# A transformer block with routed experts on one core: plane loads of the tail moved ahead of a wait, TensorE's share of the planes, and the place of every second row scatter

## The chip, the core and the metric

The kernel runs on one core of a Trainium2 chip, in float32 throughout, as one program. The metric is the device time of that core in microseconds (us). The engines are TensorE (PE, with its weight loads PEld), VectorE (DVE), ScalarE (ACT), GpSimd (POOL) and SyncE (SP); each has its own stream of instructions, and they wait for each other by semaphores. In this kernel SP issues the loads, ACT the stores of the output, and POOL the indirect writes of rows to memory.

## What the kernel computes

One adaLN block on x of shape (4, 1024, 256): a linear attention with rotary embedding and a depthwise convolution, and then a layer of 32 experts, of which each token takes 6. What the change touches is the second half:

```python
h = _layernorm(x, axis=-1) * (1 + cb) + sb
...
_, top_idx = jax.lax.top_k(corrected, TOP_K)              # 6 of 32 experts for each of 4096 tokens
...
hmid = jax.nn.silu(gate) * up
y = jnp.einsum('tei,ehi->teh', hmid, down_proj)
out = jnp.einsum('teh,te->th', y, combine) + shared_out   # the weighted sum of six expert outputs, and a shared expert
...
x = x + gb * out
```

## The kernel before

After the attention, each token's row has been scattered to the areas of its experts in a table in memory (`rows`), so that the experts' work is a list of 224 blocks (`BLOCKS`) of 128 rows that belong to one expert each. The list has a length that always suffices, and the blocks at its end can be empty.

**The block loop** takes two blocks per step `p` (`DUO`, 112 steps). SP loads the rows of a block (line 470), PE transposes them (`turn_blocks`, line 1308), ACT copies the expert's weights (line 894) and the transposed rows (line 877) to where PE reads them, PE does gate and up (line 1320), ACT the silu (line 885), DVE the product with up (`middle`, line 1818, which counts up `s_hm`), PE the down projection (`down`, line 1335, which counts up `s_y`), and DVE multiplies the result by the tokens' weights (`weigh`, line 1842, two instructions, one per block, each counting up `s_yc`). Then POOL writes each block's 128 output rows to `outs` by an indirect DMA, called a put here (line 647). `outs` has six planes: plane k holds each token's k-th expert's output. PE runs ahead: in step p it does `gate_up(p)`, `turn_blocks(p + 2)`, `down(p - 2)`; DVE does `weigh(p - 2)` and then `middle(p)`; ACT does the copies of p + 2 and then the silu of p. In the first 96 blocks POOL also writes one row scatter of the last batch (line 541) after every third put. The order on every engine is the order of the Python loops: nothing else schedules. POOL's loop is:

```python
for j in range(BLOCKS):
    pool.wait_ge(s_yc, j + 1)
    nc.gpsimd.indirect_dma_start(outs, ...).then_inc(s_put[u], 16)
```

**The tail** adds, for each of eight parts of 512 tokens (the order is `TAIL`), the six planes of `outs`, multiplies by the gate and adds the sum to `x2`. SP loads the planes (`load_planes`, line 521), each 512 KB, into one of four buffers `fin[n % FIN]`, which lie over the weights of the experts 0 to 30. Three parts are loaded as soon as the puts of all filled blocks have landed (`written`); then SP waits for all puts (line 529) and for `s_y`, and loads the others, each after the part four places before it is done (`s_res`). Which planes PE adds (multiplying them by the identity into PSUM, `sum_planes`, line 1413) and which DVE adds (`add_planes`, line 1890) is the table `BY_PE`. DVE closes a part with three instructions (`close`, lines 1896 to 1899), and ACT stores it (`put_out`, line 921). One part (index `BEFORE`, 5) still lacks its shared expert: gate and up on PE (line 964), the silu on ACT (line 666), the product on DVE (line 1514), and its down projection is added by PE onto the planes' sum (`shared_down_onto`, line 1002). It stands fourth in `TAIL`.

## Time and profile before

| | us |
|---|---|
| three timed runs: median (lowest to highest) | 893.98 (886.1 to 897.25) |
| the profiled execution | 888.17 |
| its span | 885.5 |
| mean granted TensorE clock | 0.935 |

All rows below are of the profiled execution. Its own time is 2.67 us over its span, and it lies 5.81 us under the median of the timed runs. Times in a row of the timeline count from the start of the span: first the start, then the duration of the group (or from the first start to the last end), the engine, the line and the operation with what it writes and reads, the number of instructions, and in brackets how long the engine was idle before it and what ended that. A releaser called "remote" is one that the profile can't tell. "issue" is time in which an engine waited for nothing that the profile shows. The tail begins at about 818 us.

### The profile page before, as it was taken

How to read it: one execution, taken by the hardware profiler on the slowest of the kernel's cores; microseconds unless marked ns; L12 is line 12 of the kernel's file. 1: busy time of each engine (PE TensorE's matmuls, PEld its weight loads, DVE VectorE, ACT ScalarE, POOL GpSimd, SP SyncE). 2: the span in 40 equal slices, each digit the busy share in tenths (PEclk: the TensorE clock that was granted, in tenths of full speed). 3: DMA queues.
4: the chain of work that ended last, by engine and by line, in shares of the span. 5: the costliest groups of instructions: out<-in, count | busy, mean ns of one | idle time of the engine just before them, and what ended most of it. 6: DMA issues, size and time to landing. Idle time of an engine off the chain costs nothing.

```text
span 885.5 us, 13266 instructions
## 1 busy us (share of the span) xinstructions
PE 787.2 (89%) x4302; PEld 612.8 (69%) x4302; DVE 475.0 (54%) x1207; ACT 397.7 (45%) x943; POOL 411.7 (46%) x420
## 2 busy tenths in 40 slices
PE   5999999989988889679789899989999999999963
PEld 4575576576657547348678798888988898998431
DVE  3595698686765634233433343434544444445996
ACT  5366657744552362015445345435555655554000
POOL 0000000675764666726566655655565655666100
PEclk9996999996997995889999799999999999999987
DMA  9400010242237783536566565655575565559696
GB/s 329 150 9 0 1 48 8 97 160 89 119 152 246 276 344 121 210 112 199 167 203 202 203 205 195 206 197 168 171 214 186 159 195 180 181 189 364 252 413 235
DMA packets 82604, 158.43 MB, mean 179 GB/s; under 512 B 14430, under 2 KB 55523, under 8 KB 82280
## 3 DMA queue, kind: packets, MB, share of 16 engines
q1 hardware_dynamic: 58344, 96.74, 33.3%
q0 software_dynamic: 19968, 56.67, 16.2%
q10 hardware_dynamic: 4224, 4.19, 1.4%
q8 instruction: 34, 0.56, 0.3%
q14 instruction: 34, 0.28, 0.1%
HBM read 88.15 MB, written 73.57 MB: 183 GB/s over the span
## 4 chain that ended last, share of the span: by engine, by line
PE 60%; ACT 12%; DVE 10%; another core or an unknown queue 7%; issue 7%; DMA 3%; SPq 2%; ACTq 1%; DVEq 0%
PE ps_wide L1320 11%; PE ps_wide L1335 7%; PE ps_kv L1320 6%; PE ps_wide L1089 5%; PE ps_narrow L1308 4%; PE ps_wide L964 3%; ACT arena L894 3%; PE ps_kv L993 3%; ACT arena L877 2%; PE ps_wide L1111 2%; DMA arena<-expert_outs 2%; PE ps_wide L1256 2%; PE ps_kv L1111 2%; PE ps_narrow L1102 2%
## 5 line engine op out<-in xcount | busy, mean ns | idle before, releaser
L541 POOL DMA_INDIRECT expert_rows<-arena,slot_i x192 | 193.2, 1006 | 254.9 <-DVE arena L1638 152.1
L647 POOL DMA_INDIRECT expert_outs<-arena,meta x224 | 218.3, 975 | 157.5 <-DVE arena L1842 106.4
L894 ACT COPY arena<-arena 128x512 f32 x224 | 127.3, 618 | 188.5 <-remote 130.1
L1842 DVE TENSOR_SCALAR arena<-ps_wide,meta 128x256 f32<-128x256 f32 x224 | 97.9, 479 | 170.1 <-remote 115.7
L1320 PE MATMUL ps_wide<-arena 128*128 128x128 f32 x1200 | 156.5, 281 | 19.8 <-issue 11.8
L1320 PEld LDWEIGHTS ps_wide<-arena 128*128 128x128 f32 x1200 | 148.2, 195 | 33.4 <-issue 16.5
L1335 PE MATMUL ps_wide<-arena 128*128 x448 | 117.4, 386 | 0.9 <-issue 0.9
L1335 PEld LDWEIGHTS ps_wide<-arena 128*128 128x128 f32 x448 | 78.0, 194 | 8.3 <-issue 2.1
L1320 PE MATMUL ps_kv<-arena 128*128 128x128 f32 x592 | 74.5, 278 | 6.8 <-ACT arena L877 3.4
L1320 PEld LDWEIGHTS ps_kv<-arena 128*128 128x128 f32 x592 | 71.9, 193 | 11.9 <-ACT arena L877 7.1
L1089 PE MATMUL ps_wide<-arena 128*128 128x512 f32 x168 | 76.0, 601 | 2.8 <-DVE arena L1532 2.8
L1308 PE MATMUL ps_narrow<-cst,arena 128*128 128x128 f32 x448 | 68.9, 277 | 0.6 <-issue 0.6
L877 ACT COPY arena<-ps_narrow 128x512 f32<-128x512 f32 x112 | 65.3, 583 | 6.9 <-PE ps_narrow L1308 6.9
L1089 PEld LDWEIGHTS ps_wide<-arena 128*128 128x128 f32 x168 | 31.6, 192 | 39.9 <-issue 39.5
L1308 PEld LDWEIGHTS ps_narrow<-cst,arena 128*128 128x128 f32 x448 | 54.1, 144 | 1.3 <-issue 1.0
L1818 DVE TENSOR_TENSOR arena<-arena,ps_wide 128x256 f32<-128x256 f32 x75 | 31.4, 419 | 39.3 <-ACT arena L885 28.4
L964 PE MATMUL ps_wide<-arena 128*128 128x512 f32 x80 | 38.0, 624 | 5.4 <-issue 5.4
L1644 DVE SCALAR_TENSOR_TENSOR arena<-arena 128x1024 f32<-128x1024 f32 x32 | 39.6, 1280 | 0.2
L1831 DVE TENSOR_SCALAR meta<-arena 128x2 uint32 x224 | 31.2, 186 | 10.9 <-issue 10.6
L1413 PE MATMUL ps_kv<-arena,cst 128*128 128x512 f32 x44 | 23.7, 694 | 13.2 <-DMA arena<-expert_outs 13.2
L707 ACT ACTIVATE arena<-x,arena 128x256 f32<-128x256 f32 x56 | 28.3, 595 | 9.8 <-DVE arena L1456 7.1
L885 ACT ACTIVATE arena<-ps_wide 128x256 f32<-128x256 f32 x75 | 29.4, 392 | 6.9 <-remote 4.0
(235 smaller groups left out, 1062.5 us busy)
## 6 DMA issues: line engine op xcount, KB each, us to landing
arena<-expert_rows SPq DMA_DIRECT2D x224, 160.0 KB, 3.8
arena<-expert_outs SPq DMA_DIRECT2D x48, 512.0 KB, 16.5
arena<-w_experts SPq DMA_DIRECT2D x32, 384.0 KB
expert_rows<-pad_row SPq DMA_DIRECT2D x33, 160.0 KB
out<-x ACTq DMA_DIRECT2D x8, 512.0 KB, 10.0
expert_outs<-arena,meta POOLq DMA_INDIRECT x224
x<-x SPq DMA_DIRECT2D x3, 1024.0 KB, 11.1
h_cols<-arena SPq DMA_DIRECT2D x6, 512.0 KB
```

The source lines that it names most:

```text
L541: nc.gpsimd.indirect_dma_start(rows, bass.IndirectOffsetOnAxis(ap=slots_i[b % 2][:, t, k:k + 1], axis=0), hrows[b % 2][:, t, :], None, bou ...
L647: nc.gpsimd.indirect_dma_start(outs, bass.IndirectOffsetOnAxis(ap=meta_i[:, j % METAS, 1:2], axis=0), yb[j % OUTS], None, bounds_check=las ...
L877: nc.scalar.copy(xbt[:, p % 2, :], ps_narrow[:, p % 2]).then_inc(s_xbc, 1)
L894: last = nc.scalar.copy(wgu[:, j % 4:j % 4 + 1, :], wall[:, bass.ds(expert[j], 1), 0:DOWN])
L964: last = mm(ps_wide[:, slot, m], w[:, c, m * P:(m + 1) * P], shared_cols[i][c], start=(c == 0), stop=(c == C - 1))
L1089: last = mm(ps_wide[:, slot, m], w[:, c, m * P:(m + 1) * P], rhs[:, c, hf * HALF:(hf + 1) * HALF], start=(c == 0), stop=(c == C - 1))
L1111: last = mm(out_banks(hf)[:, i // 2, (i % 2) * D:(i % 2 + 1) * D], num[:, hf, c, i * P:(i + 1) * P], wo_g[:, c, :], start=(c == 0), stop=( ...
L1308: last = nc.tensor.transpose(ps_narrow[:, p % 2, (i * C + c) * P:(i * C + c + 1) * P], rows_in[:, u, c * P:(c + 1) * P], ident)
L1320: last = mm(bank[:, (half * DUO + i) * P:(half * DUO + i + 1) * P], wgu[:, (p * DUO + i) % 4, first:first + I], xbt[:, p % 2, (i * C + c) ...
L1335: last = mm(ps_wide[:, 1, p % 2, i * D:(i + 1) * D], hid[:, p % 2, i * P:(i + 1) * P], wall[:, bass.ds(expert[j], 1), DOWN:DOWN + D], star ...
L1644: last = v.scalar_tensor_tensor(lepe[:, c], vt[:, c, j:j + S], lw[:, c, j:j + 1], lepe[:, c], ALU.mult, ALU.add)
L1842: v.tensor_scalar(yb[j % OUTS], ps_wide[:, 1, p % 2, j % DUO * D:(j % DUO + 1) * D], meta[:, j % METAS, 0:1], None, ALU.mult).then_inc(s_y ...
```

## The change

Three things change. First, SP loads five planes (0 to 4) of the fourth part ahead of its wait for all puts, and the sixth after it (`SOONER`); the buffer's places for the five lie still below the last expert's weights. Second, `BY_PE` gives PE three planes in six parts (places 1, 3, 4, 5, 6, 7) and two in places 0 and 2, where it had three in places 3, 5 and 7; the part with the shared expert goes from the fourth place to the last in `TAIL`; its gate and up stand ahead of the fifth part on PE, its silu ahead of the fourth store on ACT, and its product in the fifth part on DVE. Third, the put of every second block waits for the `middle` of two steps later (`s_hm`) in place of its own `weigh`. Two declarations change places beside that: a small tensor in memory is declared ahead of `outs`, and an overlay in the on-chip memory is written in another order with the same addresses.

```diff
-BY_PE = [[3, 4, 5] if n in (3, 5, 7) else [4, 5] for n in range(8)]
+BY_PE = [[4, 5] if n in (0, 2) else [3, 4, 5] for n in range(8)]
...
-TAIL = [0, 1, 2, LAST[0], 3, 4] + AMONG
+TAIL = [0, 1, 2, 3, 4] + AMONG + LAST
+SHARED_AT = 4
...
-CLEAR = FIN - 1
+CLEAR, SOONER = FIN - 1, TOPK - 1
...
             for u in range(UNROLL):
                 sp.wait_ge(s_put[u], written[u])
             for n in range(CLEAR):
-                load_planes(n)
+                load_planes(n, BY_PE[n] + BY_DVE[n])
+            load_planes(CLEAR, [k for k in BY_PE[CLEAR] + BY_DVE[CLEAR] if k < SOONER])
             for u in range(UNROLL):
                 sp.wait_ge(s_put[u], 16 * ROUNDS // LAPS)
             sp.wait_ge(s_y, DUOS)
-            for n in range(CLEAR, PARTS):
-                load_planes(n)
+            load_planes(CLEAR, [k for k in BY_PE[CLEAR] + BY_DVE[CLEAR] if k >= SOONER])
+            for n in range(FIN, PARTS):
+                load_planes(n, BY_PE[n] + BY_DVE[n])
...
             for j in range(BLOCKS):
                 u = j % UNROLL
-                pool.wait_ge(s_yc, j + 1)
+                if j % DUO and j // DUO + 2 < DUOS:
+                    pool.wait_ge(s_hm, j // DUO + 3)
+                else:
+                    pool.wait_ge(s_yc, j + 1)
...
-            shared_silu(LAST[0])
             for n in range(PARTS):
+                if n == SHARED_AT - 1:
+                    shared_silu(LAST[0])
                 put_out(n)
...
             pe.wait_ge(s_yc, BLOCKS)
-            shared_gate_up(LAST[0])
             for n in range(1, PARTS):
+                if n == SHARED_AT:
+                    shared_gate_up(LAST[0])
                 sum_planes(n)
...
-            add_planes(0)
-            close(0)
-            add_planes(1)
-            shared_mid(LAST[0])
-            close(1)
-            for n in range(2, PARTS):
+            for n in range(PARTS):
                 add_planes(n)
+                if n == SHARED_AT:
+                    shared_mid(LAST[0])
                 close(n)
```

On PE, these are the last rows of the program before, from the first part's planes on (line 1413 sums planes, 964 is the shared gate and up, 1002 its down projection; x4 is two planes, x6 three):

```order
L1413 MATMUL ps_narrow<-arena,cst 128x512 x4
L964 MATMUL ps_wide<-arena 128x512 x8
L1413 MATMUL ps_kv<-arena,cst 128x512 x4
L1413 MATMUL ps_narrow<-arena,cst 128x512 x4
L1413 MATMUL ps_kv<-arena,cst 128x512 x6
L1002 MATMUL ps_kv<-arena 128x256 x8
L1413 MATMUL ps_narrow<-arena,cst 128x512 x4
L1413 MATMUL ps_kv<-arena,cst 128x512 x6
L1413 MATMUL ps_narrow<-arena,cst 128x512 x4
L1413 MATMUL ps_kv<-arena,cst 128x512 x6
```
And after the change (the same three are now lines 1420, 971 and 1009):

```order
L1420 MATMUL ps_narrow<-arena,cst 128x512 x4
L1420 MATMUL ps_kv<-arena,cst 128x512 x6
L1420 MATMUL ps_narrow<-arena,cst 128x512 x4
L1420 MATMUL ps_kv<-arena,cst 128x512 x6
L971 MATMUL ps_wide<-arena 128x512 x8
L1420 MATMUL ps_narrow<-arena,cst 128x512 x6
L1420 MATMUL ps_kv<-arena,cst 128x512 x6
L1420 MATMUL ps_narrow<-arena,cst 128x512 x6
L1420 MATMUL ps_kv<-arena,cst 128x512 x6
L1009 MATMUL ps_kv<-arena 128x256 x8
```
The eight matmuls of the shared down projection have moved from the middle to the very end, and the shared gate and up from the second place to the fifth.

On SP, the end before, from the loads ahead of the wait on (line 521 loads a plane; `s_outputs_put` are the puts, `s_result` a closed part):

```order
L521 DMA arena<-expert_outs 128x1024 x17
L521 DMA arena<-expert_outs 128x1024 [waits s_outputs_put9,s_outputs_put8,s_outputs_put10,s_outputs_put7,s_outputs_put11,s_outputs_put6,s_outputs_put12,s_outputs_put5,s_outputs_put13,s_outputs_put4,s_outputs_put14,s_outputs_put3,s_outpu
L521 DMA arena<-expert_outs 128x1024 x5
L521 DMA arena<-expert_outs 128x1024 [waits s_result]
L521 DMA arena<-expert_outs 128x1024 x5
```
And after (line 522):

```order
L522 DMA arena<-expert_outs 128x1024 x22
L522 DMA arena<-expert_outs 128x1024 [waits s_outputs_put9,s_outputs_put8,s_outputs_put10,s_outputs_put7,s_outputs_put11,s_outputs_put6,s_outputs_put12,s_outputs_put5,s_outputs_put13,s_outputs_put4,s_outputs_put14,s_outputs_put3,s_outpu
L522 DMA arena<-expert_outs 128x1024 [waits s_result]
L522 DMA arena<-expert_outs 128x1024 x5
L522 DMA arena<-expert_outs 128x1024 [waits s_result]
```
Five loads have moved ahead of the wait for the puts, so that 23 stand there in place of 18, and behind it one load stands ahead of the first wait for a closed part in place of six.

On POOL, the last scatters and puts before (line 647 is a put, 541 a row scatter):

```order
L541 DMA expert_rows<-arena,slot_i 139392x320
L647 DMA expert_outs<-arena,meta 24576x256 [waits s_down_weighted] x3
L541 DMA expert_rows<-arena,slot_i 139392x320
L647 DMA expert_outs<-arena,meta 24576x256 [waits s_down_weighted] x128
L85 UNCONDITIONAL_BRANCH
```
And the same place after (lines 653 and 544):

```order
L544 DMA expert_rows<-arena,slot_i 139392x320
L653 DMA expert_outs<-arena,meta 24576x256 [waits s_mid]
L653 DMA expert_outs<-arena,meta 24576x256 [waits s_down_weighted]
L653 DMA expert_outs<-arena,meta 24576x256 [waits s_mid]
L544 DMA expert_rows<-arena,slot_i 139392x320
L653 DMA expert_outs<-arena,meta 24576x256 [waits s_down_weighted]
L653 DMA expert_outs<-arena,meta 24576x256 [waits s_mid]
```
No instruction has moved, but every second put now waits for `s_mid`, which is the `middle` of two steps later.

## Rows read from the trace of the kernel before

**Rows 1.** The page's costliest groups: count, busy us, mean ns, idle before it and releaser.

```profile
L647 POOL DMA_INDIRECT expert_outs<-arena,meta x224 | 218.3, 975 | 157.5 <-DVE arena L1842 106.4
...
L894 ACT COPY arena<-arena 128x512 f32 x224 | 127.3, 618 | 188.5 <-remote 130.1
...
L1320 PE MATMUL ps_wide<-arena 128*128 128x128 f32 x1200 | 156.5, 281 | 19.8 <-issue 11.8
...
L1320 PE MATMUL ps_kv<-arena 128*128 128x128 f32 x592 | 74.5, 278 | 6.8 <-ACT arena L877 3.4
```
**Rows 2.** Timeline, one pair of steps late in the block loop.

```profile
782.32 1.03 PE L1335 MATMUL ps_wide<-arena 128*128 x4
...
782.89 0.98 POOL L647 DMA_INDIRECT expert_outs<-arena,meta  x1 [0.30 <-issue]
...
784.91 0.88 DVE L1842 TENSOR_SCALAR arena<-ps_wide,meta 128x256 f32<-128x256 f32 x2 [2.28 <-remote]
...
784.93 1.14 ACT L894 COPY arena<-arena 128x512 f32 x2 [2.91 <-remote]
...
785.67 0.97 POOL L647 DMA_INDIRECT expert_outs<-arena,meta  x1 [1.80 <-DVE arena L1842]
...
786.61 2.05 PE L1320 MATMUL ps_wide<-arena 128*128 128x128 f32 x16 [0.18 <-ACT arena L877]
...
786.88 0.42 DVE L1818 TENSOR_TENSOR arena<-arena,ps_kv 128x256 f32<-128x256 f32 x1 [1.09 <-ACT arena L885]
...
786.94 0.98 POOL L647 DMA_INDIRECT expert_outs<-arena,meta  x1 [0.30 <-issue]
...
789.51 0.97 POOL L647 DMA_INDIRECT expert_outs<-arena,meta  x1 [0.30 <-issue]
...
791.49 0.88 DVE L1842 TENSOR_SCALAR arena<-ps_wide,meta 128x256 f32<-128x256 f32 x2 [1.75 <-remote]
```
**Rows 3.** Timeline, the first and last put of a run of six.

```profile
739.46 0.97 POOL L647 DMA_INDIRECT expert_outs<-arena,meta  x1 [1.72 <-DVE arena L1842]
...
745.86 0.97 POOL L647 DMA_INDIRECT expert_outs<-arena,meta  x1 [0.30 <-issue]
...
748.26 0.88 DVE L1842 TENSOR_SCALAR arena<-ps_wide,meta 128x256 f32<-128x256 f32 x2 [4.59 <-remote]
```
**Rows 4.** What SP's queue waited for from 700 us on: total, times, longest.

```profile
SPq L529 <- DMA expert_outs<-arena,meta: 16.1, 2, 15.9
```
**Rows 5.** Busy time by stretch; the last three columns are granted clock, DMA share, GB/s.

```profile
815.00:822.00 7.00, 6.47 (x18) 3.31 (x18) 5.69 (x9) 0.00 (x0) 5.25 (x6) 1.00 0.41 148
...
822.00:830.00 8.00, 8.00 (x21) 3.46 (x20) 7.79 (x8) 1.02 (x1) 1.95 (x2) 1.00 0.44 120
...
842.00:853.00 11.00, 5.04 (x12) 2.21 (x12) 10.73 (x9) 0.00 (x0) 0.00 (x0) 0.78 1.04 414
...
870.00:874.00 4.00, 3.56 (x5) 1.53 (x6) 3.21 (x3) 0.00 (x0) 0.00 (x0) 0.50 0.89 356
```
**Rows 6.** Timeline of the tail.

```profile
818.40 3.73 DVE L1890 TENSOR_TENSOR arena<-arena 128x1024 f32<-128x1024 f32 x3
...
825.61 32.39 SPq L521 DMA_DIRECT2D arena<-expert_outs  x30
...
833.86 5.31 PE L1413 MATMUL ps_kv<-arena,cst 128*128 128x512 f32 x12
...
839.01 3.62 PE L1002 MATMUL ps_kv<-arena 128*128 128x256 f32 x16
...
852.02 6.86 PE L1413 MATMUL ps_kv<-arena,cst 128*128 128x512 f32 x12 [5.96 <-DMA arena<-expert_outs]
...
870.44 7.88 PE L1413 MATMUL ps_kv<-arena,cst 128*128 128x512 f32 x12 [7.19 <-DMA arena<-expert_outs]
...
874.62 2.48 DVE L1890 TENSOR_TENSOR arena<-arena 128x1024 f32<-128x1024 f32 x2 [1.34 <-DMA arena<-expert_outs]
...
878.43 1.22 DVE L1896 TENSOR_TENSOR arena<-arena,ps_kv 128x1024 f32<-128x1024 f32 x1 [1.33 <-PE ps_kv L1413]
...
880.94 1.22 DVE L1899 TENSOR_TENSOR x<-x,arena 128x1024 f32<-128x1024 f32 x1
```

More of the change, by code:

```diff
@@ L155, in adaln_block_kernel @@
         fin = [[take(PART, D) for _ in range(TOPK)] for _ in range(FIN)]
[L156 removed]
+        assert at[0] <= wall_end and (CLEAR * TOPK + SOONER) * PART * D <= (E - 1) * WCOLS
         at[0] = 0
@@ L513, in _, with load_planes @@
                 load_blocks(g, False)
-            def load_planes(n):
+            def load_planes(n, planes):
                 if n >= FIN:
@@ L519, in load_planes @@
                 first = ORDER[TAIL[n]] * PART * P
-                for k in BY_PE[n] + BY_DVE[n]:
+                for k in planes:
                     sp.dma_start(fin[n % FIN][k], outs[k * T + first:k * T + first + PART * P, :].rearrange(
```

7 lines of the change are left out of this document (3 added, 4 removed).

## The prediction

> **What bounds the kernel now.** I read the page's costliest groups first, then the timeline of the block loop, then the end: SP's waits, the busy time by stretch and the timeline of the tail.
>
> In the block loop PE is the engine with the least idle time: ahead of the gate and up matmuls it idles 19.8 + 6.8 us in all, of which 11.8 us are "issue", so that some 14.8 us are waits for ACT's copies [rows 1]. ACT and DVE idle far more, and most of it ends by "remote" (130.1 us for ACT's weight copy, [rows 1]). The reader is to see in [rows 2] what stands behind that. PE's down projection is over at 782.32 + 1.03 = 783.35, but DVE and ACT, which wait for PE's results, go on at 784.91 and 784.93, together, 1.56 us later. What does end just before is POOL's run of puts: the last began at 782.89, 2.02 us earlier. In the next pair the last put begins at 789.51, and DVE goes on at 791.49, 1.98 us later. So two steps make one cycle of 791.49 - 784.91 = 6.58 us: DVE and ACT are let go, run two steps in a rush, POOL issues four puts 1.28 us apart (785.67 to 789.51), and what PE signals meanwhile is seen only after them. In a run of six puts (739.46 to 745.86) DVE goes on 2.40 us after the last began [rows 3]. First put + 1.45 us for each put of the run gives 779.05 + 5.8 = 784.85 (the run of four ahead of 784.91 begins three times 1.28 us before 782.89), 785.67 + 5.8 = 791.47 and 739.46 + 8.7 = 748.16, each within 0.1 us of the row. I take this as the rule of this kernel: a put holds PE's signals for 1.45 us, a run adds up because POOL issues faster than that, and a gap of over 1.45 us starts a new run. PE loses little by it, since it is two steps ahead: 0.18 us of idle ahead of its next gate and up [rows 2].
>
> In the tail, SP's wait for the last puts takes 15.9 us [rows 4]. While it lasts the DMA engines run empty: their share is 0.41 and 0.44 from 815 to 830, and 1.04 at 414 GB/s once the rest of the loads is out [rows 5]. Those 30 loads go out from 825.61 [rows 6]; the last part's PE planes are there at 870.44, its DVE planes at 874.62, and PE and DVE both waited for them. The end is then: PE's 12 matmuls (7.88 us, at a granted clock of 0.50 at their start, the lower of the two levels, after 7.19 us without work), the close from 878.43 to 882.16 (3.73 us), and the store up to 885.5 (3.4 us) [rows 5, 6].
>
> **The change part by part.**
>
> *Five loads ahead of the wait.* Five planes are 2.62 MB, 6.4 us at the 414 GB/s of [rows 5]. The room for them, counted as unused DMA share, is (1.04 - 0.41) x 7 us up to 822 and (1.04 - 0.44) x 3.6 us up to 825.6: 6.6 us. They just fit. SP's queue is moved past nothing else that is due: it stood in the wait. Behind the wait 25 loads are left. Before, the 27 up to the last part's PE planes took 870.44 - 825.61 = 44.8 us, 1.66 us each with the stores between them, and all 30 took 49.0 us, 1.63 each. So the last part's PE planes, now loads 20 to 22 behind the wait, land at 825.6 + 22 x 1.66 = 862.1, and the last DVE plane at 825.6 + 25 x 1.63 = 866.4. SP still waits for a closed part ahead of each later group, but that comes early: by DVE's pace below, at 832, 840 and 846, when the DMA engines still have queued loads.
>
> The last puts now share the engines with these loads until about 825, so the wait itself may end later. No row shows such a put; I bound it by nothing and by a load's 1.66 us, and take 0.5, near the lower end, because the room above just suffices. The Trainium skill's page "DMA: Bandwidth & Descriptors" (section "Queues, rings and completion order") says that a DMA engine goes round the queues that have work, one packet each; by it the put does share, and the sum would take the upper end, 1.66 us. No row tells the two apart.
>
> *Three planes on PE in six parts, the shared part last.* DVE adds a plane in 3.73 / 3 = 1.24 us [rows 6] and closes a part in 3.73. From 818.4 it now has two parts of 7.5 us (three adds), six of 6.2 (two adds), and the shared product (1.2): seven parts end at 818.4 + 2 x 7.5 + 5 x 6.2 + 1.2 = 865.6, just when the last planes land; two adds more, and DVE would be ready to close at 868.9. PE's three planes are 12 matmuls in the trace, which counts each twice: 5.31 us when PE has worked on, 6.86 after 5.96 us of idle time, 7.88 after 7.19 [rows 6]. For the first seven parts this lies beside DVE's work. In the last part it does not: the planes land at 862.1, PE has idled about 3.5 us by then, and behind the 12 there now stand the 16 of the shared down projection, 3.62 us at full clock [rows 6]. I take 6.86, the row with the nearest idle time: 862.1 + 6.9 + 3.6 = 872.6. The bounds are 5.31 + 3.62 (871.0) and 7.88 + 3.62 x 7.88 / 5.31 = 13.3 (875.4). PE, not DVE, is late next. The close and the store follow: 872.6 + 3.73 + 3.4 = 879.7, against 885.5. The tail gains 5.8 us (3.0 to 7.4), less 0.5 for the wait: 5.3. The gate and up (7 us on PE), the silu and the product of the shared part are beside the third to fifth part, where PE and ACT have room.
>
> *Every second put in mid-step.* The second put of a step waited for its own weigh and for POOL; now it waits for the product of two steps later. In [rows 2] that product ends at 786.88 + 0.42 = 787.30, and with the 0.3 us that POOL took behind DVE's first weigh (784.91 + 0.44 to 785.67) the put moves from 786.94 to about 787.6, and the two behind it to 788.9 and 790.2. Queued behind the waiting put on POOL are the next step's puts and, in the first 96 blocks, a scatter after each third put; DVE waits for a put only 14 blocks later, which is long enough. The gap to the first put is now 1.9 us, over 1.45, so the run starts anew at 787.6 with three puts: held to the end, PE's signals come at 787.6 + 3 x 1.45 = 791.95, 0.46 us later than now. But let go after the second put of that run, at 787.6 + 2.9 = 790.5, they would come 1 us earlier, and PE's 0.18 us of idle time would go. The bounds over the loop: 14.8 us gained, all of PE's waits for ACT [rows 1]; and 0.46 us x 28 pairs in the later half and as much in 24 pairs of the first 48 steps (the middle steps have the extra work of the units, which covers it), 24 us lost. I take the row that I have, the pair of [rows 2], and let half of 28 pairs lose 0.46 and half gain 0.18: 14 x 0.28 = 4 us lost.
>
> The other two declarations cost nothing that a row shows.
>
> *Sum*, against the profiled execution's own 888.17: - 5.8 + 0.5 + 4 = - 1.3, 886.9. That execution lies 5.8 under the median of the timed runs; the four times shown have a mean of 891.4, 3.2 above it. I add this: 890.
>
> **The rivals.**
>
> *The hold is broken.* If spacing the puts lets PE's signals through in every step, PE never waits for ACT: 14.8 us go, and the tail's 5.3: 868.1, with the 3.2 us 871. For it: the gap of 1.9 us exceeds 1.45. Against: the third and fourth put still follow at 1.28, and the signals of [rows 2] fall beside these.
>
> *The hold grows, and the kernel is slower.* One mechanism, in the loop: the last put of each pair comes 0.46 us later and everything waits for it, in the 52 pairs counted above: 24 lost, 5.3 gained, 906.9, with the 3.2 us 910. It decides from 0.1 us per pair on, where it eats the tail's gain. For it: in all three runs of [rows 2, 3] the release follows the end of the run. Against: PE is two steps ahead, and part of 0.46 us is covered in steps where PE is late for other reasons.
>
> *The tail's gain is lost at its end.* PE's last part stays at the lower clock all through: 12 matmuls in 2 x 5.31 and 16 in 2 x 3.62 us make 17.9, the close begins at 880.0, and the span ends at 887.1, 1.6 later than before. With the loop's 4 us and the 0.5: 894, with the 3.2 us 897. For it: 0.50 at 870 to 874 [rows 5]. Against: the 7.88 us there are already less than 10.6, so the clock rose within them. The Trainium skill's page "TensorE: Matmul & The Clock Gate" (section "What's actually happening") calls the slow level the default that work releases; by it the 16 behind the 12 run at the full level, and the sum stays at 3.62.
>
> **How the numbers follow.** My forecast 0.5, the hold broken 0.22, the hold grown 0.13, the tail's gain lost 0.15. About 2% (18 us) is what a measurement of this kernel can tell from no change, as its three runs lie 1.2% apart. Faster by over that is only a broken hold with most of its gain: 0.16. Slower by over that is the grown hold at its full price: 0.1. Within: 0.74. The range is 871 to 907: from the broken hold to just under the grown one, whose full price needs every pair.
>
> **What would show it.** In the changed trace: 23 loads ahead of SP's wait, and the DMA share from 815 to 826 (relative to the loop's end) near 1; the last part's PE planes some 8 us earlier after the wait; the 12 and 16 matmuls on the chain at the end, and 5 to 6 us less from the end of the loop to the end of the span. In the loop, the gap between the first and second put of a pair grows to about 1.9 us; a pair takes 6.6 to 7.0 us if I am right, 6.2 if the hold is broken. I am wrong if PE's waits for ACT's copies fall to near nothing, or if the loop is longer by over 10 us.

## The result, and the profile after

| | before | after |
|---|---|---|
| median of the timed runs, us (lowest to highest) | 889.99 (882.46 to 897.25, 10 runs) | 898.17 (890.21 to 902.6, 10 runs) |
| the profiled execution, its span | 888.17, 885.5 | 894.18, 892.3 |
| up to DVE's first add of the tail | 818.4 | 830.6 |
| of it the block loop, from step 0's first matmul on | 419.7 | 435.4 |
| tail, from DVE's first add to the end of the span | 67.1 | 61.7 |

The ratio is 1.0103, with a 95% interval of 1.0057 to 1.0148: the changed kernel is about 1% slower, where the forecast was a small gain on the profiled execution. All ratios here are of executions in the faster of the two states that this chip shows, so they can differ from ratios of the medians. The two halves of the change did opposite things. The tail is 5.4 us shorter (forecast: 5.3). The loop ends 12.2 us later (forecast: 4). Counted from its own start it is 15.7 us longer, because step 0 began 3.5 us earlier in the changed kernel's execution. These are PE's rows of step 0 in the timelines, before and after:

```profile
398.72 2.05 PE L1320 MATMUL ps_wide<-arena 128*128 128x128 f32 x16 [0.24 <-ACT arena L877]
```

```profile
395.25 1.94 PE L1327 MATMUL ps_wide<-arena 128*128 128x128 f32 x15 [0.24 <-ACT arena L883]
```

No edit in this document changes the work ahead of step 0, and yet step 0 begins at 383.3 to 400.8 us in the 19 profiled executions. So the end of the loop in a single execution says less than the length of the loop does.

**The loop.** Groups on the page of the changed kernel's profile, columns as in [rows 1]:

```profile
L653 POOL DMA_INDIRECT expert_outs<-arena,meta x224 | 218.1, 974 | 173.4 <-DVE arena L1850 91.7
L900 ACT COPY arena<-arena 128x512 f32 x224 | 127.4, 617 | 213.6 <-remote 126.4
...
L1327 PE MATMUL ps_wide<-arena 128*128 128x128 f32 x1200 | 156.0, 279 | 28.4 <-issue 14.8
...
L1327 PE MATMUL ps_kv<-arena 128*128 128x128 f32 x592 | 75.2, 277 | 4.8 <-issue 4.7
```

Against [rows 1], POOL's idle time ahead of its puts goes from 157.5 to 173.4 us and ACT's ahead of its copies from 188.5 to 213.6; PE's ahead of gate and up goes from 26.6 to 33.2, only 6.6 of the 15.7 us. The rest doesn't stand as idle time on PE's rows (some matmuls come out longer), so totals don't show the mechanism. The timeline of three steps late in the loop does, beside [rows 2]:

```profile
765.66 0.88 DVE L1850 TENSOR_SCALAR arena<-ps_wide,meta 128x256 f32<-128x256 f32 x2 [3.22 <-remote]
...
766.42 0.97 POOL L653 DMA_INDIRECT expert_outs<-arena,meta  x1 [2.05 <-DVE arena L1850]
...
768.11 0.87 DVE L1850 TENSOR_SCALAR arena<-ps_wide,meta 128x256 f32<-128x256 f32 x2
768.33 0.97 POOL L653 DMA_INDIRECT expert_outs<-arena,meta  x1 [0.93 <-DVE arena L1826]
...
769.61 0.98 POOL L653 DMA_INDIRECT expert_outs<-arena,meta  x1 [0.30 <-issue]
769.69 1.03 PE L1342 MATMUL ps_wide<-arena 128*128 x4
...
770.76 0.88 DVE L1850 TENSOR_SCALAR arena<-ps_wide,meta 128x256 f32<-128x256 f32 x2 [0.76 <-issue]
...
770.89 0.97 POOL L653 DMA_INDIRECT expert_outs<-arena,meta  x1 [0.30 <-issue]
...
772.17 0.98 POOL L653 DMA_INDIRECT expert_outs<-arena,meta  x1 [0.30 <-issue]
...
772.34 0.60 PE L1315 MATMUL ps_narrow<-cst,arena 128*128 128x128 f32 x4
...
772.78 1.03 PE L1342 MATMUL ps_wide<-arena 128*128 x4
...
773.45 0.98 POOL L653 DMA_INDIRECT expert_outs<-arena,meta  x1 [0.30 <-issue]
...
775.71 0.88 DVE L1850 TENSOR_SCALAR arena<-ps_wide,meta 128x256 f32<-128x256 f32 x2 [1.90 <-remote]
...
775.74 1.14 ACT L900 COPY arena<-arena 128x512 f32 x2 [3.04 <-remote]
```

The first put, at 766.42, stands alone, as the change wants: the next comes 1.91 us later, behind the product (L1826). But that next one opens a run of five, 1.28 us apart, from 768.33 to 773.45. Early in it PE's signals still pass: the down projection is over at 769.69 + 1.03 = 770.72, and DVE weighs at 770.76. What PE ends later, the transposes at 772.94 and the down projection at 773.81, ACT and DVE see only at 775.74 and 775.71, 2.26 us after the last put began; 768.33 + 5 x 1.45 = 775.58. Before, a cycle was two steps and one run of four in 6.58 us, 3.29 a step. Now it is three steps and 1 + 5 puts in 775.71 - 765.66 = 10.05 us, 3.35 a step. The cycle ahead of this one, up to 765.66, has the same six puts in the same places. Not every cycle is like it: counted by puts less than 1.34 us apart, the later 54 steps have ten runs of five and seven of four, where the kernel before has 22 runs of four and none of five.

**The tail.** Busy time by stretch, to be read beside [rows 5] (in order the stretch, PE, PEld, DVE, ACT and POOL with their counts, then as there):

```profile
827.00:835.00 8.00, 7.47 (x23) 3.97 (x22) 7.08 (x11) 0.38 (x1) 6.17 (x7) 1.00 1.03 388
835.00:839.00 4.00, 4.00 (x10) 1.71 (x9) 3.93 (x4) 0.00 (x0) 1.20 (x2) 1.00 0.63 228
876.00:880.00 4.00, 3.78 (x9) 1.82 (x10) 3.67 (x3) 0.00 (x0) 0.00 (x0) 1.00 1.05 408
```

The timeline of the tail, beside [rows 6]:

```profile
830.60 3.74 DVE L1898 TENSOR_TENSOR arena<-arena 128x1024 f32<-128x1024 f32 x3
...
835.53 0.97 POOL L653 DMA_INDIRECT expert_outs<-arena,meta  x1 [0.30 <-issue]
...
876.22 5.39 PE L1420 MATMUL ps_kv<-arena,cst 128*128 128x512 f32 x12 [2.27 <-DMA arena<-expert_outs]
...
881.45 3.62 PE L1009 MATMUL ps_kv<-arena 128*128 128x256 f32 x16
...
885.17 1.22 DVE L1904 TENSOR_TENSOR arena<-arena,ps_kv 128x1024 f32<-128x1024 f32 x1 [1.83 <-PE ps_kv L1009]
```

The timeline of SP's queue, from the load with which it goes on:

```profile
839.86 0.82 SPq L522 DMA_DIRECT2D arena<-expert_outs  x2
```

The DMA share before the end of SP's wait is 1.03 and then 0.63, where it was 0.41 and 0.44: the 23 loads are out. SP's queue goes on at 839.86 (at 825.61 before). From there the last part's PE planes take 876.22 - 839.86 = 36.4 us, against 44.8. The granted clock is 1.00 at 876 to 880, where it was 0.50 at the corresponding place; PE had idled 2.27 us there, not 7.19. PE's 12 and 16 matmuls, the close and the store follow one another to the end of the span at 892.3.

### The profile page after: what moved, and what is told of

Same layout as the page of the kernel before. It is cut to its first block, busy times and chain, and to the rows that moved or that the text cites. A ratio compares the mean times of both kernels' runs of the same rounds, so it can differ in the third digit from the quotient of the medians.

```text
span 892.3 us, 13287 instructions
## 1 busy us (share of the span) xinstructions
PE 778.4 (87%) x4314; PEld 605.6 (68%) x4314; DVE 470.5 (53%) x1204; ACT 397.8 (45%) x943; POOL 413.0 (46%) x420
## 4 chain that ended last, share of the span: by engine, by line
PE 57%; DVE 11%; another core or an unknown queue 10%; ACT 9%; issue 7%; DMA 3%; SPq 1%; ACTq 1%; DVEq 0%
PE ps_wide L1327 13%; PE ps_wide L1342 7%; PE ps_kv L1327 6%; PE ps_narrow L1315 5%; PE ps_wide L1096 5%; ACT arena L900 2%; DMA arena<-expert_outs 2%; PE ps_wide L1118 2%; PE ps_wide L1089 2%; PE ps_kv L1118 2%; ACT arena L883 2%; PE ps_kv L1000 2%; PE ps_wide L1263 1%; PE ps_narrow L1109 1%
## 5 line engine op out<-in xcount | busy, mean ns | idle before, releaser
L653 POOL DMA_INDIRECT expert_outs<-arena,meta x224 | 218.1, 974 | 173.4 <-DVE arena L1850 91.7
L900 ACT COPY arena<-arena 128x512 f32 x224 | 127.4, 617 | 213.6 <-remote 126.4
L1327 PE MATMUL ps_wide<-arena 128*128 128x128 f32 x1200 | 156.0, 279 | 28.4 <-issue 14.8
L1327 PEld LDWEIGHTS ps_kv<-arena 128*128 128x128 f32 x592 | 72.8, 193 | 8.9 <-issue 6.4
L1096 PE MATMUL ps_wide<-arena 128*128 128x512 f32 x168 | 75.8, 599 | 2.8 <-DVE arena L1540 2.8
L1826 DVE TENSOR_TENSOR arena<-arena,ps_wide 128x256 f32<-128x256 f32 x75 | 31.4, 419 | 42.0 <-ACT arena L891 31.9
L971 PE MATMUL ps_wide<-arena 128*128 128x512 f32 x80 | 35.8, 596 | 0.9 <-issue 0.9
L1000 PE MATMUL ps_kv<-arena 128*128 128x256 f32 x80 | 24.8, 479 | 12.5 <-DVE arena L1522 12.5
L1000 PEld LDWEIGHTS ps_kv<-arena 128*128 128x128 f32 x80 | 19.5, 250 | 19.2 <-DVE arena L1522 15.0
```

Of the source, the lines that this page charges most:

```text
L653: nc.gpsimd.indirect_dma_start(outs, bass.IndirectOffsetOnAxis(ap=meta_i[:, j % METAS, 1:2], axis=0), yb[j % OUTS], None, bounds_check=las ...
L900: last = nc.scalar.copy(wgu[:, j % 4:j % 4 + 1, :], wall[:, bass.ds(expert[j], 1), 0:DOWN])
L971: last = mm(ps_wide[:, slot, m], w[:, c, m * P:(m + 1) * P], shared_cols[i][c], start=(c == 0), stop=(c == C - 1))
L1000: last = mm(ps_kv[:, t // 2, (t % 2) * D:(t % 2 + 1) * D], mid[i][:, c, t * P:(t + 1) * P], wsd[:, c, :], start=(c == 0), stop=(c == C - 1))
L1096: last = mm(ps_wide[:, slot, m], w[:, c, m * P:(m + 1) * P], rhs[:, c, hf * HALF:(hf + 1) * HALF], start=(c == 0), stop=(c == C - 1))
L1327: last = mm(bank[:, (half * DUO + i) * P:(half * DUO + i + 1) * P], wgu[:, (p * DUO + i) % 4, first:first + I], xbt[:, p % 2, (i * C + c) ...
```

## The experiments

All stage times below are of one profiled execution each: the first 48 steps from the first weight load of step 0's gate and up to that of step 48's, the later 54 from step 56's to step 110's, the tail as above. The executions profiled of e6 and e7 took 11.4 and 3.9 us more than their medians (926.6 and 883.38). "Delay" in the expectations is the time from the end of a group of PE's transposes or down matmuls to the count-up of its semaphore. Ratios are to the kernel before, with 95% intervals.

| kernel | ratio | first 48 | later 54 | tail |
|---|---|---|---|---|
| before | 1 | 200.2 | 177.7 | 67.1 |
| after | 1.0103 (1.0057 to 1.0148) | 209.0 | 182.1 | 61.7 |
| e1, tail alone | 0.9916 (0.9878 to 0.9954) | 198.2 | 176.0 | 62.1 |
| e2, puts alone | 1.0131 (1.0082 to 1.0179) | 206.0 | 180.7 | 66.6 |
| e7, tail, mid-step puts in the later half | 1.0043 (0.9987 to 1.0100) | 203.2 | 180.3 | 63.4 |
| e8, tail, mid-step puts in the first half | 1.0045 (0.9975 to 1.0115) | 206.2 | 176.7 | 63.7 |
| e17, tail without the five early loads | 0.9996 (0.9946 to 1.0046) | 200.5 | 175.9 | 66.6 |
| e4, no puts in the later half | 0.9835 (0.9778 to 0.9893) | 201.7 | 167.1 | 60.8 |
| e16, later puts from ACT's queue | 0.9875 (0.9799 to 0.9951) | 202.3 | 167.8 | 66.5 |
| e3, one memset, puts 1.36 apart | 1.0036 (0.9999 to 1.0073) | 204.1 | 180.5 | 68.7 |
| e5, two memsets and waits, 1.85 apart | 1.0427 (1.0352 to 1.0502) | 199.5 | 174.3 | 82.8 |
| e6, three memsets and waits, 2.0 or more apart | 1.0569 (1.0485 to 1.0653) | 202.4 | 187.8 | 84.4 |
| e9, tail, 1.40 apart in the later half | 1.0062 (1.0013 to 1.0110) | 202.5 | 180.4 | 67.2 |
| e10, tail, 1.40 in the whole loop | 1.0081 (1.0033 to 1.0129) | 204.7 | 183.6 | 63.0 |
| e11, tail, 1.50 in the later half | 1.0087 (1.0046 to 1.0128) | 200.9 | 181.9 | 64.0 |
| e12, tail, 1.50 in the whole loop | 0.9979 (0.9936 to 1.0021) | 197.3 | 178.2 | 64.8 |
| e13, tail, pairs with 1.74 behind them | 1.0107 (1.0046 to 1.0167) | 197.0 | 183.6 | 63.5 |
| e14, the same in the whole loop | 1.0122 (1.0059 to 1.0185) | 207.6 | 186.4 | 64.5 |
| e15, tail, pairs with 1.60 behind them | 1.0057 (1.0016 to 1.0099) | 199.5 | 185.2 | 65.7 |

### The two parts of the change, apart

e1 is the changed kernel with the old wait of the puts, e2 the kernel before with the new one:

```diff
-                if j % DUO and j // DUO + 2 < DUOS:
-                    pool.wait_ge(s_hm, j // DUO + 3)
-                else:
-                    pool.wait_ge(s_yc, j + 1)
+                pool.wait_ge(s_yc, j + 1)
```

> The changed kernel with the puts as before: each put waits for its own weigh, so only the tail differs from the kernel before. Theory A (the loop's 12.2 us are the mid-step puts' doing): the loop ends as before, the tail keeps its 5.4 us: 884.5 us, a ratio of 0.994 (0.991 to 0.997). Rival B (the loop is longer for another reason in the change, as the declarations moved in memory or the tail's new code, or by chance of that one execution): the loop's end stays late, and the time is near the changed kernel's, 898, ratio 1.01; by chance alone between the two.

> The kernel before with the mid-step puts alone, its tail untouched. Theory A: the loop is longer by about 12 to 13 us, and nothing is given back: 903 us, ratio 1.014 (1.010 to 1.018), slower than the changed kernel. Rival B (the puts are not the cause): 890, ratio 1.00.

Both fell as theory A has it: 0.9916 and 1.0131, each within its range. In times of that session (before: 881.7) the tail gains 7.4 us and the mid-step puts cost 11.6. Together that would be 4.2 us slower, and the whole change measured 9.2 (1.0103). The difference of 5 us is within what the three intervals leave open, so the cost of the puts is known as about 11 to 16 us: the loop itself, from step 0 on, is 10.8 us longer than before in e2, 15.7 in the changed kernel, and 1.4 shorter in e1. e1 beats both kernels, and no other run did better with all the work in it. The start of its tail (DVE's first add and the last put):

```profile
810.03 3.73 DVE L1895 TENSOR_TENSOR arena<-arena 128x1024 f32<-128x1024 f32 x3
...
814.95 0.97 POOL L650 DMA_INDIRECT expert_outs<-arena,meta  x1 [0.30 <-issue]
```

SP's queue there goes on, behind the wait for the last puts, at:

```profile
820.00 0.79 SPq L522 DMA_DIRECT2D arena<-expert_outs  x2
```

The puts of e2 over three of its steps (the timeline of POOL) show the changed kernel's cycle again, one put, then five up to 762.23, then one:

```profile
755.23 0.97 POOL L650 DMA_INDIRECT expert_outs<-arena,meta  x1 [1.97 <-DVE arena L1845]
757.13 0.97 POOL L650 DMA_INDIRECT expert_outs<-arena,meta  x1 [0.93 <-DVE arena L1821]
...
762.23 0.97 POOL L650 DMA_INDIRECT expert_outs<-arena,meta  x1 [0.30 <-issue]
765.12 0.97 POOL L650 DMA_INDIRECT expert_outs<-arena,meta  x1 [1.91 <-DVE arena L1845]
```

e7 and e8 restrict the new wait to one half, by `j >= FULL and` or `j < FULL and` ahead of its condition (`FULL` is 112).

> The changed kernel with the mid-step puts in the later 112 blocks alone. By the traces so far, the mid-step put costs the later 54 steps 4.4 to 4.7 us (182.1 and 180.7 against 177.7 and 176.0), because a put set apart leaves a run of five behind it in every three steps in place of runs of four in every two. Theory A: the first 48 steps stay at 198 to 202 us, the later 54 take 180 to 182: 6.5 gained in the tail, 4.6 lost: ratio 0.998 (0.994 to 1.002). Rival E (the loss is in the scatter stage, and the later steps only follow): the later 54 steps take 176 to 178, ratio 0.992.

> The changed kernel with the mid-step puts in the first 112 blocks alone, where scatters go between them. Theory A: the first 48 steps take 205 to 209 us against 198 to 200, the later 54 stay at 176 to 178; 6.5 gained in the tail, 6 to 9 lost: ratio 1.001 (0.997 to 1.005). Rival (the early difference is the chance of single executions, whose first 48 steps lie between 198 and 204 without any change there): 198 to 204 us, ratio 0.993.

By the stages theory A holds in the half with the new wait: with the mid-step puts the later 54 steps take 182.1, 180.7 and 180.3 us, without them (before, e1, e8, e17) 175.9 to 177.7, so 4.5 us in the mean; the first 48 take 209.0, 206.0 and 206.2, against 197.0 to 204.1 in the thirteen kernels whose first half has the old wait and no memsets, with a mean of 200.9, so 6.2 us. The times themselves (1.0043 and 1.0045) are each higher than these stages give, e7's also higher than theory A's range, and with intervals 0.011 and 0.014 wide they can't divide the loss between the halves. In e7, too, the first 48 steps took 203.2 us, over the 198 to 202 expected.

e17 takes the early loads out of the tail of e1 (`SOONER = 0`):

> The new tail alone, without the five loads ahead of the wait for the last puts: three planes on PE in six parts and the shared part last stay. By the prediction's working the last part's PE planes then are loads 25 to 27 behind the wait again and land 44.8 us after it, as before, and PE needs 12 + 16 matmuls (6.9 to 7.9 and 3.6 us) behind them, where it needed 12: the tail is 3 to 4 us longer than before in place of 5 shorter: ratio 1.004 (1.000 to 1.008) against 0.992 for the whole tail. If the planes moved to PE are what counts: 0.992 to 0.996.

The time is that of the kernel before, 0.9996, and the tail 66.6: without the five loads ahead of the wait the tail's gain is gone (4.5 us of e1's 5.0). What is left to the planes moved to PE, about 0.5, is less than the 2.0 us by which the tails of e1, e7, e8 and the changed kernel differ among each other. The loss of 3 to 4 us that I expected didn't come, as the row of PE's last planes in its timeline shows:

```profile
866.21 5.39 PE L1417 MATMUL ps_kv<-arena,cst 128*128 128x512 f32 x12 [1.93 <-DMA arena<-expert_outs]
```

SP's wait ends at 821.61 in that trace, so the planes are there 866.21 - 821.61 = 44.6 us behind it, as expected. But PE's 12 matmuls then take 5.39 us in place of 7.88: PE had idled 1.93 us before them, not 7.19 [rows 6]. SP's wait also ended 5.9 us after DVE's first add in this execution, in place of 7.2.

### What holds PE's signals

e4 leaves the puts of the later 112 blocks out:

```diff
+                if j >= FULL:
+                    nc.gpsimd.memset(spare_p[:], 0.0).then_inc(s_spare, 1)
+                    pool.wait_ge(s_spare, j - FULL + 2)
+                    continue
                 nc.gpsimd.indirect_dma_start(outs, ...
```

> The kernel before without the puts of the later 112 blocks: GpSimd only signals with a small memset in their place, the rows of expert_outs of these blocks aren't written, and the planes at the end are loaded, at the same size, from x. PE's, DVE's and ACT's work is unchanged. Theory A (the puts on GpSimd are what holds PE's signals): DVE and ACT go on within 0.1 to 0.4 us of the down projection's end, a pair falls to PE's own 6.18 us, the later half gains 28 x 0.4 = 11 us, and SP's wait for the last puts ends with the loop, some 5 us more: 874, ratio 0.982. Rival D (the delay is of PE's signals by themselves, or of the engines that wait, and the puts only fall beside it): DVE and ACT still go on 1.5 us late every second step, a pair stays at 6.6, and only the wait at the end gains: 885, ratio 0.994.

Theory A: 167.1 us for 54 steps, 3.09 a step, PE's own pace. e16 keeps the bytes and changes the queue:

```diff
+                for j in range(max(q * DUO, FULL), (q + 1) * DUO):
+                    act.wait_ge(s_yc, j + 1)
...
+                    act.dma_start(outs[(j - FULL) * P:(j - FULL + 1) * P, :], yb[j % OUTS]).then_inc(late_put(j)[0], 16)
```

> The kernel before with the puts of the later 112 blocks issued by ScalarE's DMA queue in place of GpSimd, each as one plain DMA of the same 128 rows of 1 KB to fixed rows of expert_outs (so not to the rows that the routing names), one step later than its weigh; the planes at the end are loaded, at the same size, from x. Theory A' (GpSimd's issuing of a put is the hold): as without late puts, signals on time (mean delay under 0.2 us), the later 54 steps 167 to 169 us. Rival I (the writes themselves are the hold): mean delay near 1 us and 174 to 178 us. ACT's own cost of issuing is at most 0.1 to 0.2 us a step beside 0.9 us in which it is idle.

167.8 us, 3.11 a step. The timeline of e16 (L1357 is the down projection, L1867 the weighing, ACTq L925 the puts):

```profile
742.37 1.03 PE L1357 MATMUL ps_wide<-arena 128*128 x4
...
743.44 0.88 DVE L1867 TENSOR_SCALAR arena<-ps_wide,meta 128x256 f32<-128x256 f32 x2 [1.36 <-PE ps_wide L1357]
743.50 0.33 ACTq L925 DMA_DIRECT2D expert_outs<-arena  x1
...
743.92 0.43 ACTq L925 DMA_DIRECT2D expert_outs<-arena  x1
```

PE's down projection ends at 742.37 + 1.03 = 743.40, and DVE goes on at 743.44, 0.04 us later, where it was 1.56 in [rows 2]. ACT's queue issues two DMAs of 128 rows of 1 KB each within the step and nothing waits for them. So writing the bytes doesn't hold PE's signals; putting them out by GpSimd's indirect DMAs does. e16 changes the engine, the kind of DMA and the rows at once: a plain DMA from GpSimd, and a scatter to the routing's rows from another queue, were not run. The Trainium skill's page "DMA: Bandwidth & Descriptors" (section "SWDGE vs HWDGE vs iDMA") says that descriptors of GpSimd's DMAs are written by software on its cores, and those of SP's and ACT's DMAs are made by hardware; the runs agree insofar as of the two kinds only the puts of GpSimd delay PE (mean delay 1.0 us before, 0.05 in e16). What in that writing holds a signal of PE, no run here shows.

### What parts a run of puts

The prediction's rule said that a gap over 1.45 us starts a new run. e3 puts a small memset and a wait for it behind each of the later puts; e5 and e6 do it two and three times:

```diff
+                for n in range(FILL if j >= FULL else 0):
+                    nc.gpsimd.memset(spare_p[:], 0.0).then_inc(s_spare, 1)
+                    pool.wait_ge(s_spare, FILL * (j - FULL) + n + 2)
```

> The kernel before, with one small memset of GpSimd and a wait for it behind each put of the later 112 blocks, so that puts can't follow each other at 1.28 us but at 1.5 or a little more. Theory A, the rule of the prediction (each put holds PE's signals 1.45 us, only puts closer than that add up): runs no longer add up, PE's signals arrive in every step, a pair of steps falls from 6.58 to about 6.2 us, and the later half gains up to 28 x 0.38 = 11 us: 879, ratio 0.988. Rival C (PE's signals wait until GpSimd has no put left to issue, however the puts are spaced within the run): the run of four is longer by 3 x 0.25 us and the release later by it, a pair takes 7.0 to 7.3: 28 x 0.5 = 14 us lost, 904, ratio 1.016.

e3 came out at 1.36 us between puts, under the 1.45, and so tested nothing; it was a miss of the experiment.

> As the spaced kernel, with two memsets behind each put of the later 112 blocks. One memset brought the puts only from 1.28 to 1.37 us apart, under the 1.45 of the rule, so it was no test of it; two should bring 1.5 to 1.7. Theory A (puts over 1.45 us apart don't add up; what hurts is a run, and a run of five, 7.25 us, is longer than PE's two steps of 6.18): single puts throughout, steps of 3.09 to 3.2 us in the later half as without puts, 177.7 falls to 167 to 173 us over the 54 steps: 873 to 878, ratio 0.985 to 0.995. If the gap comes out over 1.6, GpSimd itself needs 3.2 to 3.4 us a step, and the gain shrinks to nothing. Rival C (signals wait for a GpSimd with nothing left to issue): the runs stay and are longer by 0.3 us a put, 3.4 to 3.6 us a step, 6 to 16 us lost, ratio 1.007 to 1.018.

> The same with three memsets, puts 1.6 to 1.9 us apart. Theory A: no run adds up, PE's signals are never over 1.5 us late, but two puts need 3.2 to 3.8 us, so GpSimd sets the step: the later half takes 54 x 3.2 to 3.8, 173 to 205 us. It shows whether the delay of PE's signals goes even where the step doesn't gain by it. Rival C: the delay of PE's signals grows with the spacing, over 2 us in the mean.

In e5 the puts are 1.85 us apart and rival C falls; the gain of theory A (0.985 to 0.995) doesn't come either. Its timeline (L1313 transposes, L1340 down, L899 ACT's copies, L1847 weighing):

```profile
740.46 0.97 POOL L649 DMA_INDIRECT expert_outs<-arena,meta  x1 [0.61 <-POOL spare_p L653]
...
741.15 0.60 PE L1313 MATMUL ps_narrow<-cst,arena 128*128 128x128 f32 x4
...
741.87 1.14 ACT L899 COPY arena<-arena 128x512 f32 x2 [1.18 <-PE ps_narrow L1313]
...
742.32 0.97 POOL L649 DMA_INDIRECT expert_outs<-arena,meta  x1 [0.61 <-POOL spare_p L653]
...
743.06 0.48 DVE L1847 TENSOR_SCALAR arena<-ps_wide,meta 128x256 f32<-128x256 f32 x1 [1.08 <-DMA expert_outs<-arena,meta]
```

Between puts at 740.46 and 742.32, PE's transposes end at 741.75 and ACT goes on at 741.87. The delay has a mean of 0.1 us in e5 and e6, against 1.0 before, by the count-ups that the traces hold. But two puts now need 3.7 us, more than a step. DVE comes to wait for put buffers (at 743.06 its releaser is a put's DMA), and the end waits for a backlog: the tail is 82.8 us. The freedom from the hold is shown, and it costs more than it brings.

e9 to e12 have the new tail of e1 and try to keep the gap just over 1.45, with two memsets (1.40 us) or five (1.50) and a single wait; e13 to e15 space pairs only, under `if j % DUO`, with twelve, twelve and eight memsets. This is the one of e9 and e10:

```diff
+            def space():
+                for n in range(2):
+                    nc.gpsimd.memset(spare_p[:, n:n + 1], 0.0).then_inc(s_spare, 1)
+                filled[0] += 2
+                pool.wait_ge(s_spare, filled[0])
```

> The new tail with the puts as before, and two memsets with a single wait behind each put of the later 112 blocks, for a gap of about 1.5 us: over the 1.45 of the hold, under the 1.55 that two puts in a step of 3.09 us allow. Theory A: no delay of PE's signals, steps of 3.1 us, no backlog on GpSimd: the later 54 steps take 167 to 169 us against 176 to 178, 8 to 10 us less than the tail alone: 865, ratio 0.981 (0.975 to 0.987), faster than the kernel before and the changed one. If the gap comes out under 1.45 the runs stay and the time is that of the tail alone, 0.992; over 1.6, GpSimd falls behind and the end waits for it, as with two memsets and two waits.

> The same spacing in the whole loop, behind each scatter too. In the first 48 steps GpSimd has 2.67 puts and scatters a step, 4.0 us at a gap of 1.5, where the steps take 4.1 to 4.2 us now. Theory A: PE's signals are on time there as well, and the first 48 steps take as long as GpSimd needs or less, 190 to 198 us against 198 to 202; with the later half of the kernel above some 5 us below it, ratio 0.975. Rival F (the early steps are set by GpSimd's own rate and the loads that wait for its scatters): the first 48 steps grow with the gap, by up to 48 x 2.67 x 0.22 = 28 us, ratio 1.00 or above.

> The new tail, the puts as before, and five memsets with a single wait behind each put of the later 112 blocks. One memset gave puts 1.36 us apart and two gave 1.40, both under the rule's 1.45, and runs still added up; two with two waits gave 1.85, and the delay of PE's signals was gone (0.1 us in the mean against 1.0), but GpSimd fell behind and the end waited 16 us for it. At 0.034 us a memset, five give 1.50. Theory A: over 1.45, so no run adds up: mean delay of PE's signals under 0.4 us, steps of 3.1 to 3.15 us, the later 54 steps 167 to 170 us against 176 for the tail alone, and GpSimd (3.0 us a step) keeps up: ratio 0.983 (0.976 to 0.990). Rival G (the limit lies higher, between 1.50 and 1.85): runs of four as before or mixed, steps of 3.25 to 3.4, 176 to 183 us, ratio 0.992 to 1.006 as with two memsets.

> The same spacing of 1.50 in the whole loop, behind scatters too. Theory A: in the first 48 steps, too, PE's signals come on time (mean delay under 0.5 us against 1.4 to 1.7); GpSimd needs 2.67 x 1.5 = 4.0 us a step, 192 us for 48, near the 198 of the tail alone, so these take 192 to 200 us; ratio 0.980. Rival F: GpSimd is behind by then and the loads that wait for its last scatters come later; the first 56 steps are longer by up to 48 x 2.67 x 0.22 = 28 us against 232, ratio 1.0 or above.

> The new tail, puts as before, and twelve memsets with a single wait behind every second put of the later 112 blocks: two puts 1.28 us apart, then a gap of 1.74. GpSimd needs 3.02 us a step, under PE's 3.09. Theory A, with the limit between 1.50 and 1.69 (in the kernel with two memsets a gap of 1.48 still joined two pairs, one of 1.69 parted them): runs of two, PE's signals at most 2.9 us late, which two steps of 6.18 cover, and mostly on time: steps of 3.1 to 3.15, the later 54 steps 167 to 170 us against 176 for the tail alone: ratio 0.982 (0.975 to 0.989). Rival H (the limit lies over 1.74): runs of four and more as before, 3.26 to 3.4 us a step, 176 to 184 us, ratio 0.992 to 1.005.

> The same in the whole loop, the gap behind the scatter where one follows. Theory A: in the first 48 steps GpSimd needs 2.67 x 1.28 + 0.46 = 3.9 us a step, under the 4.13 to 4.17 that they take, so runs end at two or three, PE's signals come less late (under 1 us in the mean against 1.4 to 1.7), and these steps take 190 to 198 us; later half as above: ratio 0.978. Rival F (there GpSimd is behind and what waits for its scatters comes later): 202 to 215 us for the first 48 steps, ratio 0.985 to 1.00.

> As the pairs of the later half, with eight memsets: a gap of 1.60 us behind each pair. If the limit is under 1.60, as with 1.74: steps of 3.1, ratio 0.982; if it lies between 1.60 and 1.74, runs of four stay and the time is that of the tail alone or a little over it, ratio 0.992 to 1.002.

None of these gained on e1; by their intervals six are slower than the kernel before, and e12 is the same. All seven missed theory A (0.975 to 0.983), and e11, e13, e14 and e15 came out above the ranges of their rivals too. In the first 48 steps e10 and e14 took 204.7 and 207.6 us, as rival F has it, and e12 197.3, as theory A has it. Why spacing makes kernels slower than e1 that keep the hold was not tested further. In e9 and e10 the gap stayed under 1.45. e11 is the one that breaks the rule. Its timeline (L1323 transposes, L1350 down, L908 ACT's copies, L1858 weighing):

```profile
762.46 0.97 POOL L659 DMA_INDIRECT expert_outs<-arena,meta  x1 [1.41 <-DVE arena L1858]
...
763.96 0.97 POOL L659 DMA_INDIRECT expert_outs<-arena,meta  x1 [0.28 <-DVE arena L1858]
...
767.19 0.60 PE L1323 MATMUL ps_narrow<-cst,arena 128*128 128x128 f32 x4
...
767.63 1.03 PE L1350 MATMUL ps_wide<-arena 128*128 x4
...
769.94 0.97 POOL L659 DMA_INDIRECT expert_outs<-arena,meta  x1 [0.28 <-issue]
...
771.36 0.88 DVE L1858 TENSOR_SCALAR arena<-ps_wide,meta 128x256 f32<-128x256 f32 x2 [2.59 <-remote]
771.37 1.14 ACT L908 COPY arena<-arena 128x512 f32 x2 [4.06 <-PE ps_narrow L1323]
```

Six puts stand 1.50 us apart (762.46 to 769.94). PE's transposes are over at 767.79 and its down projection at 768.66, and ACT and DVE go on at 771.37 and 771.36, 1.42 us after the last put began. The mean delay is 0.8 us, and the later half takes 181.9 us. In e13 a gap of 1.74 behind a pair at 1.28 (1.51 a put) doesn't part it from the next either (the timeline again):

```profile
775.82 0.97 POOL L659 DMA_INDIRECT expert_outs<-arena,meta  x1 [1.38 <-DVE arena L1858]
...
778.87 0.97 POOL L659 DMA_INDIRECT expert_outs<-arena,meta  x1 [0.28 <-POOL spare_p L652]
...
783.16 0.97 POOL L659 DMA_INDIRECT expert_outs<-arena,meta  x1 [0.30 <-issue]
...
784.88 0.88 DVE L1858 TENSOR_SCALAR arena<-ps_wide,meta 128x256 f32<-128x256 f32 x2 [3.34 <-remote]
```

Six puts from 775.82 to 783.16, release at 784.88; 775.82 + 6 x 1.45 = 784.52. So a put holds for 1.45 to 1.5 us, and a run goes on through an average of 1.50 us a put, and not through 1.85. Where between them the limit lies is open, and whether it is the gap that counts is open too: e5 and e6 also wait two and three times for GpSimd's own memsets behind each put, where e9 to e15 wait once. Two puts in a step of 3.09 us allow 1.54.

## Why the prediction was wrong

**The step that failed** is the loop term, and in it above all what it puts at nothing. Its "let half of 28 pairs lose 0.46 and half gain 0.18: 14 x 0.28 = 4 us lost" counts the later half alone. The 24 pairs of the first 48 steps stand in the bound and not in the sum, with no more reason than "I take the row that I have". These steps took 8.8 us more in the changed kernel (209.0 against 200.2), and 6.2 in the mean given above. (The eight steps between the two stages took 33.9 against 31.9, within the 29.9 to 36.9 of the other kernels.) The whole loop took 15.7 us more from step 0 on, 10.8 in e2, and 11.6 in e2's time; the upper bound of 24 held. The prediction's own sign of being wrong, a loop longer by over 10 us, came.

In the later half the term came out at 4.4 us (4.5 in the mean), but by luck, as the steps behind it went otherwise. The gap that I forecast came (1.9; 1.91). What failed is what follows it: "the run starts anew at 787.6 with three puts". It starts anew with five. The late put is joined by the two of the next step, which DVE weighs meanwhile (768.11), and by two more, weighed at 770.76 before the queue is empty. A run of four is held 4 x 1.45 = 5.8 us, which PE, two steps or 6.18 us ahead, nearly covers; a run of five is held 7.25, which it doesn't. So in the rows shown nothing of the 0.18 came back, and each three steps lose 10.05 - 3 x 3.29 = 0.18 us against before; 18 such cycles would make 3.2 of the 4.4 us. That the fifth put is what costs is read from these rows and counts; no run changed the length of a run alone.

In the first 48 steps, with scatters between the puts, runs of seven to nine come more often (again counted under 1.34 us): eight times in the changed kernel, eight in e2 and seven in e8, against three to five in the other kernels counted (before, e1, e3, e5, e6, e7, e17). That these runs cost the 6.2 us is likely by the same reasoning, and not shown; that the mid-step puts do is shown by e2 and e8.

**The rule under it** was half right. Its hold of 1.45 us a put, adding up over a run, fits the releases shown here to 0.4 us, and e4 and e16 show GpSimd's indirect DMAs as its cause. Its second half, a gap over 1.45 parts runs, fell in e11.

**The five loads** did what was worked out: the last PE planes land 36.4 us behind the wait (forecast 36.5), and without them the gain is gone (e17).

**The wait for the last puts** was taken 0.5 us longer, 1.66 at most. It ends 839.86 - 830.60 = 9.26 us after DVE's first add, and 9.97 in e1, against 7.21 before: 2.1 and 2.8 longer, both over the upper bound. The last put lands 4.33 and 5.05 us after its start (835.53 and 814.95), where it took 2.25 before (its start at 823.36 in the trace before). (As landing counts here that SP's queue goes on.) The loads were still out then: the DMA share is 1.01 from 836 to 837 in the changed kernel. In e7, where the last put begins later, at 828.30, and the share is 0.06 or less from 827 to 830, it takes 2.24 us in spite of the early loads. The Trainium skill's page "DMA: Bandwidth & Descriptors" (section "Queues, rings and completion order"), by which a DMA engine goes round the queues that have work, spoke against the value I chose. The traces agree in direction, with 2.1 and 2.8 us; the price that I put on it, one load's 1.66, was too small.

**PE's end** was taken at 6.86 + 3.62 us and is 5.39 + 3.62: the clock was at its higher level throughout. So two sizes of the tail were off by about 1.5 us in opposite directions, and that its 5.4 us agree with the forecast is luck.

**The rivals.** The broken hold didn't come, and its 14.8 us were misread: the trace names ACT's copies for 7.1 and 3.4 us of the idle time, and "issue" for 11.8 and 3.3. A gap ahead of one put in two leaves the rest of the puts to follow at 1.28. The grown hold is the one that came nearest, at half to two thirds of its price and by another way (longer runs, not later ones). The tail's gain lost to the lower clock didn't come (1.00 at 876 to 880). As all of that lay in the range from 871 to 907, so does the median of 898.17; the sign of the forecast, a gain of 1.3 us on the profile's basis, does not stand.

## What to carry to other kernels

Before a step is moved in a loop of several engines, count what piles up behind it, in every stage of the loop. Here a transfer that waits for a later event didn't spread the queue, it made the next burst longer, and by the rows the burst counts when it outlasts the lead of the engine that sets the pace (7.25 against 6.18 us). Indirect DMAs from GpSimd delayed TensorE's signals while they were issued back to back; plain DMAs of the same bytes from ACT's queue didn't, so in a loop like this what needs no indices is worth trying on another queue. A change of two independent parts is worth timing in its parts: here one gained 0.8% and the other lost 1.3%.

## What the runs showed of the hardware that was not expected

- PE's semaphore signals arrive late while GpSimd issues indirect DMAs: 1.45 to 1.5 us for each of a run, mostly up to the run's end. ACT's and DVE's own signals don't: late in the loop, before and after the change, those in the traces come within 0.01 us. Without the puts or with puts from ACT's queue the loop runs at 3.09 to 3.11 us a step, against 3.29.
- It is the later puts of a run that hold. By a count over the changed kernel's trace, about 41 of the 46 signals that PE sends under the first put of a run arrive within 0.08 us, and about 1 of the 78 under the third or a later one.
- Puts 1.50 us apart (e11, one wait behind each) still add up, puts 1.85 us apart (e5, two waits) don't (mean delay 0.8 and 0.1 us).
- A memset of 128 x 1 on GpSimd costs its stream 0.034 us next to another one (1.36 us a put with one, 1.40 with two), and a second wait for its own semaphore some 0.45 us (1.40 with one wait, 1.85 with two).
- SP's queue, which waits for the last put, goes on 4.3 to 5.05 us after that put's start while loads keep the DMA share near 1 (the changed kernel and e1), and 2.24 to 2.25 when they don't (e7 and before).
